# Two row tiles worked side by side at the start of a graph layer with a mixture of experts

## The diff under test

Row tiles 0 and 1 go through their groups in turn, (0, 0), (1, 0), (0, 1), (1, 1) and so on (START), with lists of what of hid is made before each of these twelve steps. The first 1280 columns of both rows are loaded early, and the rest of both after x. Rows 2 and 3 are loaded in two parts, the first 1792 columns after the first three groups of the row in the same buffer were transposed, the rest after its last. Row tile 0's residual, norm, gate and rank move from row tile 1's and 2's groups into those of row tile 2, beside row tile 1's.

```diff
+START = [(i, g) for g in range(NG) for i in range(2)]
+HALF = GROUPS[3][0] * P
...
         NORM_BY = [
-            [("stats", 4), ("stats", 6), ("root", 0), ("pair", 0), ("pair", 1), ("stats", 10), ("root", 1),
-             ("pair", 2), ("pair", 3), ("pair", 4), ("stats", 14)],
...
+            [("stats", 4), ("root", 0), ("pair", 0), ("stats", 6), ("pair", 1), ("stats", 10)],
+            [("root", 1), ("pair", 2), ("pair", 3)],
+            [("stats", 12), ("pair", 4), ("stats", 14)],
+            [("stats", 16)],
+            [("stats", 18)],
+            [("root", 2), ("pair", 5), ("pair", 6), ("pair", 7), ("stats", 20), ("pair", 8)],
+            [("stats", NT)],
+            [("root", 3)],
+            [("pair", 9), ("pair", 10), ("pair", 11)],
+            [("pair", 12)],
             [], []]
         SPLIT_BY = [
...
+            [("root", 0), ("pair", 0), ("pair", 1)],
+            [("root", 1)],
+            [("pair", 2), ("pair", 3)],
+            [("pair", 4)],
+            [],
+            [("root", 2), ("pair", 5)],
+            [("pair", 6), ("pair", 7)],
+            [("pair", 8), ("root", 3)],
+            [("pair", 9)],
+            [("pair", 10)],
+            [("pair", 11)],
+            [("pair", 12)]]
+
+        def nth(i, g):
+            return START.index((i, g)) if isinstance(i, int) and i < 2 else NG * i + g
...
SP, loads:
-                sp.dma_start(adj_in[:, 0, 0:FIRST], adj[0:P, 0:FIRST]).then_inc(adj_first, 16)
+                start_row(0, 0, FIRST, adj_first[0])
                 load_x(2)
-                sp.dma_start(adj_in[:, 0, FIRST:N], adj[0:P, FIRST:N]).then_inc(adj_ld[0], 16)
+                start_row(1, 0, FIRST, adj_first[1])
                 load_x(3)
...
+                start_row(0, FIRST, N, adj_ld[0])
+                start_row(1, FIRST, N, adj_ld[1])
...
+                for i in range(2):
+                    sp.wait_ge(tposed, nth(i, 2) + 1)
+                    start_row(2 + i, 0, HALF, adj_half[i])
+                sp.wait_ge(tposed, row_done(0))
+                start_row(2, HALF, N, adj_ld[0])
+                unit(1, 0)
+                sp.wait_ge(tposed, row_done(1))
+                start_row(3, HALF, N, adj_ld[1])
+                unit(1, 1)
...
ScalarE (VectorE alike, with NORM_BY and low):
+                def begin():
+                    for q, (i, g) in enumerate(START):
+                        for what, n0 in SPLIT_BY[q]:
+                            if what == "root":
+                                roots(n0)
+                            else:
+                                hidden_pair(n0)
+                        high(q, q, GROUPS[g][1])
...
VectorE, row tile 2:
+                            if third and g == 0:
+                                residual(0, 0, 0)
+                                statistics(0, 0)
...
+                            if third and g == 3:
+                                gate_low(0)
+                            if third and g == 4:
+                                choose(0, 0, 0)
+                                mark(0, 0)
...
TensorE:
-                for g in range(AHEAD):
-                    turn_adj(0, 0, g, 0)
-                body(0, False)
+                for i, g in START[0:AHEAD]:
+                    turn_adj(i, i, g, 0)
+                for q, (i, g) in enumerate(START):
+                    j, h = START[q + AHEAD] if q + AHEAD < len(START) else (2, q + AHEAD - len(START))
+                    turn_adj(j, j % 2, h, j // 2)
+                    product(i, i, g)
                 body(1, False)
```

More of the change, by code:

```diff
@@ L159, in gnn_moe @@
         tail_zero, ident_rdy = sem("tail_zero"), sem("ident_rdy")
-        wrow_ld, adj_first = sem("wrow_ld"), sem("adj_first")
+        wrow_ld = sem("wrow_ld")
+        adj_first = [sem(f"adj_first{i}") for i in range(2)]
+        adj_half = [sem(f"adj_half{i}") for i in range(2)]
         stats1, mv1, sd1, rstd1, shift1, even_norm, odd_norm, hid_hi, hid_lo = [
@@ L195, in gnn_moe, with row_done @@
         NORM_BY = [
-            [("stats", 4), ("stats", 6), ("root", 0), ("pair", 0), ("pair", 1), ("stats", 10), ("root", 1),
-             ("pair", 2), ("pair", 3), ("pair", 4), ("stats", 14)],
-            [("stats", 18), ("root", 2), ("pair", 5), ("pair", 6), ("pair", 7), ("pair", 8), ("stats", 20)],
-            [("stats", NT), ("root", 3), ("pair", 9), ("pair", 10)],
-            [("pair", 11), ("pair", 12)],
+            [("stats", 4), ("root", 0), ("pair", 0), ("stats", 6), ("pair", 1), ("stats", 10)],
[8 more added lines that the diff above has]
+            [("pair", 12)],
             [], []]
         SPLIT_BY = [
[L203 to L208, removed]
+            [("root", 0), ("pair", 0), ("pair", 1)],
[12 more added lines that the diff above has]
+            return START.index((i, g)) if isinstance(i, int) and i < 2 else NG * i + g
+        def row_done(i):
+            return nth(i, NG - 1) + 1
         def pairs(eng, body):
-            body(0, False)
             body(1, True)
@@ L346, in _, with start_row @@
                 load_x(1)
-                sp.dma_start(adj_in[:, 0, 0:FIRST], adj[0:P, 0:FIRST]).then_inc(adj_first, 16)
+                def start_row(i, c0, c1, landed):
+                    sp.dma_start(adj_in[:, i % 2, c0:c1], adj[i * P:i * P + P, c0:c1]).then_inc(landed, 16)
+                start_row(0, 0, FIRST, adj_first[0])
                 load_x(2)
-                sp.dma_start(adj_in[:, 0, FIRST:N], adj[0:P, FIRST:N]).then_inc(adj_ld[0], 16)
+                start_row(1, 0, FIRST, adj_first[1])
                 load_x(3)
@@ L368, in body @@
                         i = 2 * r + s
-                        need(sp, tposed, NG * (i - 1))
-                        if not (isinstance(i, int) and i == 0):
+                        if not (isinstance(i, int) and i < 4):
+                            sp.wait_ge(tposed, NG * (i - 1))
                             load_rows(sp, adj_in[:, s, 0:N], adj, i, adj_ld[s])
@@ L374, in body @@
                             load_xin(2, 0, r)
[L375 to L379, removed]
+                        store_x1(i - 2, s)
                         if weights and not begins:
@@ L387, in load_xin @@
                 def load_xin(i, s, r):
-                    if not (isinstance(i, int) and i < 2):
-                        sp.wait_ge(x1_st[s], 16 * r)
-                        sp.wait_ge(norm2, i - 1)
+                    sp.wait_ge(x1_st[s], 16 * r)
+                    sp.wait_ge(norm2, i - 1)
                     load_rows(sp, xin[:, s, :], x, i, xin_ld[s])
@@ L420, in load_rows_of @@
                         .then_inc(meta_ld[s], 16)
+                for i in range(2):
+                    load_rows(sp, xin[:, i, :], x, i, xin_ld[i])
+                for i in range(2):
+                    sp.wait_ge(tposed, nth(i, 2) + 1)
[6 more added lines that the diff above has]
+                unit(1, 1)
                 pairs(sp, body)
@@ L482, in hidden_pair, with high @@
                     nc.scalar.activation(hid[:, t + 1, 0, :], x_all[:, t + 1, :], ACT.Copy).then_inc(hid_hi, 1)
+                def high(n, k, nb):
+                    act.wait_ge(tposed, n + 1)
+                    need(act, mm_done, n - NBUF + 1)
+                    nc.scalar.activation(adjT[:, k % NBUF, 0, 0:nb * P], tp[k % 2][:, 0:nb * P],
+                                         ACT.Copy, scale=S_ADJ).then_inc(adj_hi, 1)
+                def begin():
[6 more added lines that the diff above has]
+                        high(q, q, GROUPS[g][1])
                 def body(r, weights):
@@ L486, in body @@
                         i = 2 * r + s
+                        third = isinstance(i, int) and i == 2
                         for g, (b0, nb) in enumerate(GROUPS):
[L488 to L499, removed]
+                            high(NG * i + g, g, nb)
+                            if third and g == 0:
+                                act.wait_ge(b1_done, 1)
+                                nc.scalar.activation(b1t[:, :], b1_ps, ACT.Copy, scale=S_H).then_inc(b1_rdy, 1)
+                            if third and g == 1:
+                                root(0, 0)
+                            if g == 3:
                                 root(i - 1, 1 - s)
@@ L504, in body @@
                                 split(r - 1, 2 * s + g // 2)
-                            if g == 4 and not (isinstance(i, int) and i == 0):
+                            if third and g == 2:
+                                split_row(0, 0, 0)
+                                gate_in(0)
+                            if g == 4:
                                 split_row(i - 1, 1 - s, r if s else r - 1)
-                            if g == 5 and not (isinstance(i, int) and i == 0):
+                            if g == 5:
                                 gate_in(i - 1)
-                            if isinstance(i, int) and i == 1 and g == 1:
-                                act.wait_ge(b1_done, 1)
```

(108 more changed lines are left out.)

## What the kernel has to compute

```python
def reference(x, adj, W, W1, b1, W2, b2, Wg, bg):     # x 3327 x 256, adj 3327 x 3327, f32
    x = x + adj @ (layernorm(x) * W)
    n = layernorm(x)
    top, ix = top_k(n @ Wg + bg, 2)                   # 8 experts
    w = softmax(top)
    h = relu(n @ W1[e] + b1[e])                       # 256 -> 1024, every expert
    y = h @ W2[e] + b2[e]                             # 1024 -> 256
    return x + sum over the two chosen experts of w * y
```

## Baseline

| | before |
|---|---|
| median of 3 runs | 659.47 us (658.91 to 661.73) |
| the profiled execution | 658.47 us |
| its span | 656.7 us |
| TensorE matmul busy, share of the span | 621.0 us, 95% |
| VectorE, ScalarE, GpSimd busy | 456.7, 309.4, 288.3 us |
| share of TensorE in the chain that ended last | 88% |
| granted TensorE clock, mean | 0.993 |

### One profiled run, no edit

One profiled execution on the slowest core, in us unless ns is written; L12 is line 12 of the kernel. 1 busy time (PEld: TensorE's weight loads), 2 busy tenths in 40 slices (PEclk: granted clock), 3 DMA queues, 4 the chain that ended last, 5 costly groups with the idle time before them and its releaser, 6 DMA issues.

```text
span 656.7 us, 18913 instructions
## 1 busy us (share of the span) xinstructions
PE 621.0 (95%) x5366; PEld 513.3 (78%) x5367; DVE 456.7 (70%) x1290; ACT 309.4 (47%) x562; POOL 288.3 (44%) x301
## 2 busy tenths in 40 slices
PE   1799999999999999999997989999999999999994
PEld 1589999999999999999985767777777777677772
DVE  4757676676766767768788777676776677776671
ACT  3757676676766744333342333233333343343331
POOL 3665665556556532131133434434434344434333
PEclk9999999999999999999998999999999999999998
DMA  8579797887887856466236544435434345344342
GB/s 283 178 259 323 283 311 266 278 292 246 309 277 269 295 163 238 154 204 184 70 79 162 103 70 66 64 57 79 67 55 74 54 73 77 60 67 81 51 55 32
DMA packets 84206, 103.55 MB, mean 158 GB/s; under 512 B 46093, under 2 KB 76363, under 8 KB 80843
## 3 DMA queue, kind: packets, MB, share of 16 engines
q1 hardware_dynamic: 71962, 85.78, 42.9%
q0 software_dynamic: 12064, 17.18, 14.6%
q10 hardware_dynamic: 144, 0.13, 0.1%
HBM read 74.36 MB, written 22.71 MB: 148 GB/s over the span
## 4 chain that ended last, share of the span: by engine, by line
PE 88%; DVE 4%; issue 2%; ACT 2%; DMA 2%; POOL 0%; DVEq 0%; SPq 0%; POOLq 0%; ACTq 0%
PE acc L1098 33%; PE tp L1203 22%; PE acc L1218 14%; PE tp L1083 11%; PE acc L1220 7%; DMA w2s<-in_x_dram 1%; DVE wst L837 1%; PE small L1110 1%; DVE hid L1005 1%; ACT w2s L476 1%; DMA out_dram<-adj_in,zi 1%; PE small L1120 1%; DVE adj_in L998 0%; ACT hid L482 0%; POOL out_dram L697 0%
## 5 line engine op out<-in xcount | busy, mean ns | idle before, releaser
L1098 PE MATMUL acc<-hid,adjT 128*128 128x256 f16 x2028 | 249.6, 274 | 0.0
L1098 PEld LDWEIGHTS acc<-hid,adjT 128*128 128x128 f16 x2028 | 196.0, 98 | 22.3
L1203 PE MATMUL tp<-adj_in,w1s 128*128 128x256 f16 (+1 forms) x1488 | 162.8, 266 | 2.5 <-issue 2.4
L1203 PEld LDWEIGHTS tp<-adj_in,w1s 128*128 x1488 | 138.8, 98 | 25.7 <-issue 4.7
L1218 PE MATMUL acc<-w2s,hid 128*128 x456 | 149.9, 379 | 2.5 <-issue 2.5
L697 POOL DMA_INDIRECT out_dram<-adj_in,zi x62 | 98.0, 1580 | 99.1 <-ACT adj_in L561 83.2
L872 DVE SCALAR_TENSOR_TENSOR adjT<-tp,adjT 128x640 f16<-128x640 f32 (+1 forms) x156 | 114.3, 734 | 36.7 <-ACT adjT L497 33.0
L497 ACT ACTIVATE adjT<-tp 128x640 f16<-128x640 f32 (+1 forms) x156 | 98.3, 631 | 72.8 <-PE tp L1083 71.9
L1220 PE MATMUL acc<-w2s,hid 128*128 x456 | 124.3, 273 | 0.0
L1083 PE MATMUL tp<-ident,adj_in 128*128 128x128 f32 x676 | 101.5, 277 | 18.7 <-DMA adj_in<-in_adj_dram 11.4
L547 ACT ACTIVATE hid<-adj_in 128x512 f16<-128x512 f32 x124 | 76.1, 628 | 82.4 <-DVE adj_in L998 82.1
(11 more groups left out here) (143 smaller groups left out, 422.1 us busy)
## 6 DMA issues: line engine op xcount, KB each, us to landing
adj_in<-in_adj_dram SPq DMA_DIRECT2D x24, 1663.5 KB, 8.9
wst<-in_L_ffn_W_dram SPq DMA_DIRECT2D x32, 512.0 KB, 4.3
adj_in<-in_L_ffn_b_dram SPq DMA_DIRECT2D x31, 128.0 KB, 3.5
out_dram<-xin SPq DMA_DIRECT2D x26, 128.0 KB, 3.2
xin<-in_x_dram SPq DMA_DIRECT2D x25, 128.0 KB, 2.0
x_rows<-x_rows SPq DMA_DIRECT2D x8, 260.0 KB
x_rows<-w1s POOLq DMA_DIRECT2D x7, 260.0 KB, 5.6
adj_in<-in_adj_dram SPq DMA_DIRECT2D x1, 1455.6 KB, 8.4
```

The source lines that it names most:

```text
L1098: last = nc.tensor.matmul(acc[s][:, 0, :], adjT[:, g % NBUF, av, b * P:(b + 1) * P], hid[:, blk, hv, :], start=(blk == 0 and n == 0), stop ...
L1203: last = nc.tensor.matmul(h_ps[c // 2][:, c % 2, slots], w, xT[:, s, xv, k, slots], start=(k == 0 and n == 0), stop=(k == KD - 1 and n == 2))
```

## A guess before measuring

No single engine was taken to bound the kernel where the change acts; after row 1, almost all TensorE. Row 1 ending 7.4 us sooner, less 0.3 us in row 2, led to a forecast of 652.4 us, range 650.0 to 655.6 us.

## On the chip

New time over old: 1.0126, so slower.

The kernel after took 668.0 us (667.77 to 669.01) against 659.43 us, medians of four runs each; the ratio is 1.0126, 95% interval 1.0106 to 1.0146. The profiled execution took 667.77 us, its span is 666.0 us, against 658.47 and 656.7 us.

What follows compares the result with a forecast made beforehand.

Steps and rivals of the forecast that it cites:

- Gain by the end of row 1: Interleaved rows 0 and 1: row 1 would end at 42 us against 49.38 us, 7.4 us gained.
- The sum: Row 1's end: first product near 19.3 us, then about 22 us of TensorE for two rows, giving 41.5 us.
- a stretch that the prediction put down to the making of hid: Old kernel until 37.35 us: TensorE works on row 0 only, at the pace at which hid is made.
- ScalarE's last part of hid: ScalarE's remaining hid tiles and evictions after 17 us end near 37 us; last two products follow, to about 41 us.
- Row 2's doubled work costs 0.3 us: Row 2 carries residual, normalisation and gate of rows 0 and 1 together, which may cost TensorE 0.3 us.
- what is gained by row 1's end reaches the end: After row 1 the chain of waits is almost all TensorE, so the 7.4 us gained should reach the end.
- The side on which it could end slower: Whole kernel 661 us if hid ends near 46 us and row 2 stalls TensorE by 3 us more.
- stacked waits: In-order waits between TensorE, ScalarE and VectorE stack up in every group, so hid ends near 46 us.
- late second parts of rows 2 and 3: With row 2's doubled work, its late second parts stall TensorE by 3 us more.

Runs made afterwards that it cites:

- run 15: Not a label: "in the same run 15 matmuls" counts matmuls; that run is the kernel after with w_lo's release moved behind hid, 661.29 us against 659.99 us.

## Review

### Why the prediction was wrong

**The main cause.** ScalarE meets the first expert's weights in program order between its evictions of row 2's first and second group, and after the change these weights come too late. Their load waits for GpSimd's release of the staging buffer, which stands behind the last part of hid, the constants and the stores of spare rows. Interleaving puts six more evictions of each of two engines ahead of the last part of hid (some 3.6 us of ScalarE's time at 0.6 us each), and ScalarE waited some 2 us longer on that way (8.4 for 6.4 us). So hid ends 6.0 us later, and the load is issued at 47.02 instead of 41.70 us, while row 1 ends 4.2 us sooner. ScalarE stood 6.21 us, TensorE 7.38 us. With the release moved to right behind hid, the kernel took 661.29 us instead of 668.0 us. With the release made about as late in the old kernel, and nothing interleaved, it took 667.77 us against 659.99 us.

**Gain by the end of row 1 (forecast 7.4 us): right in kind, too large.** It was 4.20 us. The first product began where it was forecast (19.52 us for 19.3), but two rows took 25.5 us from there and not 22. The sum let TensorE run without a break at the pace of the later groups. Its first 15 matmuls took 3.23 instead of 1.80 us, and there was another wait for hid of 1.57 us, which ended at 31.09 us. The first isn't hid's pace, since TensorE waits for hid once, ahead of the group: each of these matmuls took 417 ns where one of the next group took 273 ns, as long as those in row 2 at a granted clock of 0.50 (421 ns). But the clock is recorded as 1.00 here, so the cause stays open. The same 421 ns stand in the old kernel's first 15 matmuls (3.41 us), in a stretch that the prediction put down to the making of hid. ScalarE's last part of hid came later than forecast too: besides the wait for row 1's columns (3.50 us) it waited 1.60 and 1.37 us for transposes.

**Row 2's doubled work costs 0.3 us, and what is gained by row 1's end reaches the end: this step failed.** Row 2 took 25.03 instead of 11.82 us. The prediction charged row 2 with the following work of rows 0 and 1 and, on its slower side, with the adjacency loads. It did not ask what else is in ScalarE's program in row 2 and when that becomes free, and so missed the weights. Of the 13.2 us, 8.83 us are gaps (7.38 us behind the weights, 1.45 us behind a normalisation that took 1.72 instead of 0.41 us, until GpSimd's weight split ended) and the rest is mostly slow matmuls: the granted clock was 0.50 from 50 to 60 us, the lower of the two levels (1.2 of 2.4 GHz), behind TensorE's standstill from 47.6 us on, and a group of 15 matmuls took 3.41 us instead of 1.80 us. The clock's price alone isn't isolated: with TensorE kept busy through the first gap row 2 was 1.2 us shorter, slow matmuls came back behind the second wait, and the time stayed at 668.3 us.

**The side on which it could end slower (stacked waits, hid near 46 us, late second parts of rows 2 and 3, 661 us): the side was right, the reasons weren't.** hid ended at 41.25 us, and TensorE waited for no adjacency load after 15.77 us. Row 2's doubled work did cost something, but little that is shown: with the weights in time there were gaps of 1.06, 0.59 and 2.00 us in row 2. The last was GpSimd's. The first stood behind another side task that the change had moved into row 2, the turning of a bias: ScalarE waited 3.10 us for it ahead of scaling the weights and of the eviction. Only the second, for row 0's normalisation, is the doubled work's.

**Where the rest of the gain went.** With the weights in time the kernel was still 0.2% slower than before (ratio 1.0021), though row 1 ended 4.2 us sooner. A VectorE subtraction on 128x1 elements then took 2.56 instead of 0.14 us, until GpSimd's weight splits ended, and TensorE waited 2.00 us for the eviction behind it. The splits fell there because GpSimd's stores now stood between the early release and them: the stores ran from 47.17 to 53.23 us, though the first weights were ready to split at 48.72 us. With those two splits left out (the low parts of expert 0's first weights set to zero) the kernel took 657.95 us against 659.97 us, ratio 0.9984 (0.9965 to 1.0003), which is not clear of no change: the wait was gone, and row 2 ended 0.86 us ahead of before's. Row 1's end had been 3.61 us ahead in that run, so 2.75 us went into row 2 itself: 1.70 us of gaps, and for the rest work of row 0 and the bias that used to lie in row 1.

### What to carry to other kernels

When a stage is made to end sooner, list for the next stage everything that each in-order engine meets there, and follow every wait back to what releases it: here a side task of GpSimd released a buffer whose load stood between two evictions, and its margin was used up from both ends. A release belongs right behind the last use that it speaks of, not behind whatever else the engine has to do. Work that is moved into another stage also meets other engines' work there.

### What the runs showed of the hardware

Some VectorE operations stood until a GpSimd operation on SBUF had ended, and the wait shows in the profile as a long operation: with the early release the subtraction of 0.14 us took 2.56 us and ended at 57.51 us, GpSimd's splits at 57.47 us; in the kernel after the normalisation (0.41 us) took 1.72 us and ended at 57.43 us, GpSimd's split at 57.28 us. Others beside the same splits kept their length: an eviction out of PSUM from 53.28 us took 0.69 us, a search for the maximum from 54.52 us 0.17 us. The Trainium skill, SBUF — State Buffer, section "Who interferes with whom", says that a VectorE instruction in a two-port mode contends with GpSimd, and one with two SBUF inputs with a GpSimd instruction that reads SBUF; the one that comes second is blocked for the other's whole instruction. The subtraction, with both inputs in SBUF, agrees, and its wait lasted through two GpSimd instructions that follow each other (from 54.95 us, in the first, to the end of the second). Whether the normalisation ran in a two-port mode no run shows.

Behind a wait of 2.00 us TensorE's granted clock was 0.68 from 60 to 65 us in the run with the early release, and 12 matmuls took 2.63 us instead of 1.47 us; behind waits of 1.06 and 0.59 us in the same run 15 matmuls took 1.80 us, as at the full clock, and in the kernel after 12 matmuls took 1.47 us behind the wait of 1.57 us that ended at 31.09 us.
